# A second delta rule with a new order of work between chunk pairs, a prologue by halves, and an output by quarters

**Trace summary.** One profiled execution on the slowest core, in us unless ns is written; L12 is line 12 of the kernel. 1 busy time (PEld: TensorE's weight loads), 2 busy tenths in 40 slices (PEclk: granted clock), 3 DMA queues, 4 the chain that ended last, 5 costly groups with the idle time before them and its releaser, 6 DMA issues. The chain is left out here.

```text
span 3340.9 us, 61822 instructions
## 1 busy us (share of the span) xinstructions
PE 3005.6 (90%) x19853; PEld 1784.6 (53%) x19900; DVE 2094.8 (63%) x4572; ACT 1513.2 (45%) x2411; POOL 1965.1 (59%) x1260
## 2 busy tenths in 40 slices
PE   4799999999999779998899999999999778888788
PEld 2355555555555667764444444444444357777456
DVE  4577777777777552126767776777675366666652
ACT  2466666666666313325344444444444231112633
POOL 4478778778778320004788888888888425433500
PEclk8799999999999789998999999999999888888789
DMA  6755555555553010001000000000000000000300
GB/s 169 178 174 185 195 175 184 193 177 183 193 179 111 3 42 9 0 15 41 20 30 20 29 20 29 20 29 20 29 20 10 8 1 0 0 0 1 79 1 13
DMA packets 147586, 232.46 MB, mean 70 GB/s; under 512 B 16548, under 2 KB 85228, under 8 KB 147501
## 3 DMA queue, kind: packets, MB, share of 16 engines
q1 hardware_dynamic: 147500, 231.36, 21.7%
HBM read 147.80 MB, written 83.52 MB: 69 GB/s over the span
## 5 line engine op out<-in xcount | busy, mean ns | idle before, releaser
L438 POOL TENSOR_TENSOR sb_a_acc<-sb_a_acc,sb_a_PT 128x1024 f32<-128x1024 f32 x252 | 596.7, 2368 | 38.0 <-ACT sb_a_PT L516 31.7
L599 DVE TENSOR_REDUCE sb_a_mx<-ps_a_A 128x1 f32<-128x512 f32 x768 | 506.3, 686 | 97.3 <-PE ps_a_A L759 92.2
L516 ACT ACTIVATE sb_a_PT<-ps_a_SC 128x1024 f32<-128x1024 f32 (+1 forms) x416 | 425.7, 1023 | 309.3 <-PE ps_a_SC L782 280.6
L1674 POOL TENSOR_TENSOR sb_a_acc<-sb_a_acc,sb_a_PT 128x512 f32<-128x512 f32 (+2 forms) x384 | 487.5, 1270 | 37.2 <-ACT sb_a_PT L1770 10.5
L1770 ACT ACTIVATE sb_a_PT<-ps_a_SC 128x1024 f32<-128x1024 f32 (+2 forms) x256 | 234.3, 916 | 564.3 <-PE ps_a_SC L2049 330.7
L2068 PE MATMUL ps_a_PV<-sb_a_PT,sb_a_XN 128*128 128x512 f32 (+2 forms) x896 | 435.6, 603 | 2.2 <-ACT sb_a_PT L1770 0.7
L1863 DVE TENSOR_REDUCE sb_a_mx<-ps_a_A 128x1 f32<-128x512 f32 x384 | 256.6, 679 | 280.3 <-PE ps_a_A L2024 240.1
L2049 PE MATMUL ps_a_SC<-sb_a_QX,sb_a_XT 128*128 128x512 f32 (+1 forms) x832 | 396.7, 596 | 0.1
L759 PE MATMUL ps_a_A<-sb_a_KS,sb_a_QS 97*128 97x512 bf16 x768 | 301.2, 393 | 24.1 <-DVE sb_a_QS L591 18.3
L782 PE MATMUL ps_a_SC<-sb_a_QS,sb_a_KS 105*128 105x128 bf16 (+1 forms) x3328 | 256.8, 220 | 13.4 <-DVE sb_a_QS L613 13.4
L793 PE MATMUL ps_a_PV<-sb_a_PT,sb_a_V 128*32 128x256 f32 (+1 forms) x3328 | 266.7, 392 | 0.4 <-issue 0.3
(11 more groups left out here) (530 smaller groups left out, 5902.3 us busy)
## 6 DMA issues: line engine op xcount, KB each, us to landing
sb_a_C<-in_ctx_dram SPq DMA_DIRECT2D x64, 768.0 KB
a_KD<-sb_a_K SPq DMA_DIRECT2D x192, 256.0 KB, 4.1
sb_a_KS<-a_KD SPq DMA_DIRECT2D x256, 192.0 KB
a_KD<-sb_a_K SPq DMA_DIRECT2D x192, 144.2 KB, 2.6
sb_a_KS<-a_KD SPq DMA_DIRECT2D x256, 108.2 KB
sb_a_QP<-a_QD SPq DMA_DIRECT2D x6, 384.0 KB, 16.4
sb_a_dn<-n_L_ffn_expert_down_dram SPq DMA_DIRECT2D x1, 2048.0 KB, 15.1
a_QD<-sb_a_PT SPq DMA_DIRECT2D x3, 512.0 KB, 3.0
```

Of the source, the lines that this page charges most:

```text
L438: pool.tensor_tensor(acc[:, :], first[:, :], PT[slot(a, j)][:, :], ALU.add).then_inc(s["acc"], 1)
L516: act.activation(PT[slot(a, j)][0:n, :], SC[(a + j) % 2][0:n, :], ACT.Exp).then_inc(s["exp"], 1)
L599: v.tensor_reduce(mx[:, p, c:c + 1], A[u % 2][:, :], AXX, ALU.max).then_inc(s["am"], 1)
L1674: pool.tensor_tensor(acc[a][0:m, :], first, PT[u % 4][0:m, HQ * i:HQ * i + HQ], ALU.add).then_inc(s["acc"], 1)
```

**Starting point.**

| what | us |
|---|---|
| time, median of 3 (lowest to highest) | 3337.82 (3337.78 to 3339.6) |
| the profiled execution: its time / its span | 3342.74 / 3340.9 |
| PE busy / DVE / ACT / POOL over the span | 3005.6 / 2094.8 / 1513.2 / 1965.1 |
| second delta rule, its first instruction of VectorE on `XX` (L1031) to its last `x` | 2723.39 to 3100.92 |
| one pair there, from one first level to the next (2862.75 to 2910.52) | 47.8 |
| PE granted clock, mean of the span | 0.947 |

**Reference program.**

```python
x = x + L0_xattn(layernorm(x), ctx, ctx, mask); x = x + L0_attn(layernorm(x)); x = x + L0_ffn(layernorm(x))
x = x + L1_xattn(ctx, layernorm(x));            x = x + L1_attn(layernorm(x)); x = x + L1_ffn(layernorm(x))

def L1_attn(x):                                   # x: 32 x 64 x 128
    xc, zc = split(swapaxes(x @ W_in, 1, 2), 2)
    xs = swapaxes(silu(dwconv(xc, conv_x_w, conv_x_b)), 1, 2); zs = silu(dwconv(zc, ...))
    q, k, v, g = xs @ W_q, xs @ W_k, xs @ W_v, xs @ W_g      # H = 4 heads, DK 24, DV 48
    gk = -exp(A_log) * softplus(xs @ W_gk + dt_bias); beta = sigmoid(xs @ W_b + b_b)
    q, k = l2norm(q), l2norm(k)
    for t in range(64):                                      # per head
        S = S * exp(gk[t]); u = beta[t] * (v[t] - k[t] @ S)
        S = S + outer(k[t], u); o[t] = q[t] @ S
    o = o * rsqrt(mean(o * o) + eps) * g_norm_w * silu(g)
    return concat([o @ W_so, swapaxes(zs, 1, 2)]) @ W_out
```

**Modification.**

1. Second delta rule, between pairs. Before, VectorE after the last level made the next pair's decay input (`spread`), the old pair's scaling, the copy of its output, then the mask, the product, the factor beta, the first part, `QL` and `XX` of the next. After: beta times mask is made in advance into a tile of its own (`strengths`, after level 1); `spread` stands before the last level; `gates` multiplies the decays by it in one operation; the copy of the output goes to ScalarE; TensorE sums the decays before the old pair's value product, and forms the next pair's key products ahead of the old pair's last product.
2. Its prologue. TensorE starts with the norm and no longer waits for all weights; convolution and SiLU run in two halves; the gate columns of the projection have a PSUM bank and products of their own, so that softplus is computed while the other projections run; half of the unit scaling goes to GpSimd, a zero fill to ScalarE.
3. The first delta rule uses the same `strengths`, `gates`, `vector`.
4. Setup and first attention: `negdiag` and the load of `boB` move from setup into the attention; the bias rows are stored before the waits on weights; the queries are split, written and reloaded for the first 512 columns on their own, ahead of the second half of the first batch's keys.
5. The store stage goes; each quarter of `x` is stored inside the last stage once it is ready, the last one from two queues.

```diff
+    def strengths(self, v, s, i, beta):
+        for a in range(2):
+            v.tensor_tensor(self.SB[a], self.k.SU[:, :].unsqueeze(1).to_broadcast([P, 4, P]), beta[a]..., ALU.mult).then_inc(s["sb"], 1)
+    def gates(self, v, s, i):
+        for a in range(2):
+            wait(v, s["lt"], 2 * i + a + 1)
+            wait(v, s["sb"], 2 * i + a + 1)
+            v.tensor_tensor(self.E[a][:, :, :], self.LT[a][:, :, :], self.SB[a], ALU.mult).then_inc(s["gl"], 1)
-    def vector(self, v, s, i, beta):
+    def vector(self, v, s, i, read):
...
-            v.tensor_tensor(self.E[a][:, :, :], self.PP[a][:, 0, :, :], self.E[a][:, :, :], ALU.mult).then_inc(s["gm"], 1)
-            v.tensor_tensor(self.E[a][:, :, :], self.E[a][:, :, :], beta[a].unsqueeze(2).to_broadcast([P, 4, P]), ALU.mult)\
+            v.tensor_tensor(self.E[a][:, :, :], self.PP[a][:, 0, :, :], self.E[a][:, :, :], ALU.mult).then_inc(s["e"], 1)
...
             def pair(i, more):                                  # VectorE
-                core.vector(v, s, i, [t[:, :] for t in beg])
-                core.levels(v, s, i, 1, 3)
+                core.vector(v, s, i, "oo")
+                core.levels(v, s, i, 1, 2)
+                if more:
+                    ahead(i + 1)
+                core.levels(v, s, i, 2, 3)
                 if more:
                     front(i + 1)
-                core.levels(v, s, i, 3, LEVELS)
+                core.levels(v, s, i, 3, 4)
...
+                core.levels(v, s, i, 4, 5)
                 if more:
                     spread(i + 1)
+                core.levels(v, s, i, 5, LEVELS)
+                if more:
+                    core.gates(v, s, i + 1)
...
-                    v.tensor_copy(OA[:, bass.ds(g, 1), :]..., core.W[a][:, :, 0:DV]).then_inc(s["oc"], 1)
...
             def pair(i, more):                                  # TensorE
-                ... key products of pair i
                 core.solve(pe, s, i, 1, 3)
                 if more:
                     front(i + 1)
                 core.solve(pe, s, i, 3, LEVELS)
+                if more:
+                    core.sums(pe, s, i + 1)
                 ... W = XX @ vg
                 if more:
-                    core.sums(pe, s, i + 1)
+                    products(i + 1)
                 ... W = QL @ ug
...
+            for h in range(2):                                  # prologue, VectorE
+                r = slice(B // 2 * h, B // 2 * h + B // 2)
+                v.wait_ge(s["xzc"], 2 * h + 2)
+                ... the four taps of this half
...
+                if n % 8 == 0:                                  # prologue, TensorE
+                    pe.wait_ge(s["sl0"], n // 8 + 1)
+                    for m in range(n, n + 8):
+                        mm = pe.matmul(GA[:, m, :], XS[:, 0, P * m:P * m + P], Wp[:, AO:W3], start=True, stop=True)
...
+            pieces(0)                                           # first attention, SyncE
+            stack(0, 0, 0)
             sp.wait_ge(s["qw"], 48)
-            spread(0, 8 * T, s["ldq0"])
+            spread(*SPANS[0], s["ldq0"])
+            stack(0, 0, 1)
+            pieces(1)
...
+            for c in range(NT // 4):                            # last stage, SyncE
+                wait(sp, s["ax"], 4 * E8 * (c + 1))
+                for q in range(Q4 if c < NT // 4 - 1 else Q4 // 2):
+                    sp.dma_start(by_token[q][:, 4 * c:4 * c + 4, :], k.x[B * q:B * q + B, 4 * c:4 * c + 4, :]).then_inc(s["out"], 16)
```

More of the change, by code:

```diff
@@ L283, in stage_xattn0 @@
     NU = 26
+    SPANS = ((0, 8 * T), (8 * T, B * T))
     PTILE = 10
@@ L366, in stack, with pieces @@
                     sp.dma_start(KS[a][0:96, w, lo:hi], KD[a][:, 16 * w:16 * w + 16, lo:hi]).then_inc(s[f"kd{a}{g}"], 16)
+            def pieces(h):
+                lo, hi = SPANS[h]
+                for n, ready in enumerate((1, 3, 4)):
+                    sp.wait_ge(s["q3"], 4 * h + ready)
+                    sp.dma_start(QD[n][:, lo:hi], (Q1, Q2, Q3)[n][:, lo:hi]).then_inc(s["qw"], 16)
             def spread(lo, hi, sem):
@@ L386, in _ @@
             load(2, 0)
+            sp.dma_start(k.boB[:, :], d["L0_xattn_bo"].partition_broadcast(P)).then_inc(s["ldb"], 16)
             for g in range(2):
                 spill(0, 0, g)
[L389 to L393, removed]
+            pieces(0)
+            stack(0, 0, 0)
             sp.wait_ge(s["qw"], 48)
-            spread(0, 8 * T, s["ldq0"])
+            spread(*SPANS[0], s["ldq0"])
+            stack(0, 0, 1)
+            pieces(1)
             for g in range(2):
@@ L398, in _ @@
                 stack(1, 1, g)
-            spread(8 * T, B * T, s["ldq1"])
+            sp.wait_ge(s["qw"], 96)
+            spread(*SPANS[1], s["ldq1"])
             load(3, 1)
@@ L421, in _ @@
             norm_pool(k, pool, s["n"])
+            pool.memset(k.negdiag[:, :, :], 0.0).then_inc(s["ng"], 1)
+            for n, base in enumerate((-97, 0)):
+                pool.wait_ge(s["ng"], n + 1)
+                pool.affine_select(out=k.negdiag[:, :, :], in_=k.negdiag[:, :, :], compare_op=ALU.not_equal, fill=-1.0,
+                                   base=base, pattern=[[-1, 8], [0, P]], channel_multiplier=1).then_inc(s["ng"], 1)
+            pool.wait_ge(s["ng"], 3)
+            pool.memset(k.negdiag[96:97, :, :], 1.0).then_inc(s["ng"], 1)
+            pool.wait_ge(s["ng"], 4)
             def third(b, c):
@@ L658, in _ @@
                 residue(0, c)
[L659 to L666, removed]
+            for h, (lo, hi) in enumerate(SPANS):
+                q, q1, q2, q3 = (t[:, lo:hi] for t in (QT, Q1, Q2, Q3))
+                v.wait_ge(s["qc"], (1, NT // 4)[h])
+                v.tensor_copy(q1, q).then_inc(s["q3"], 1)
+                v.wait_ge(s["q3"], 4 * h + 1)
+                v.tensor_tensor(q, q, q1, ALU.subtract).then_inc(s["q3"], 1)
+                v.wait_ge(s["q3"], 4 * h + 2)
+                v.tensor_copy(q2, q).then_inc(s["q3"], 1)
+                v.wait_ge(s["q3"], 4 * h + 3)
+                v.tensor_tensor(q3, q, q2, ALU.subtract).then_inc(s["q3"], 1)
             for c in range(4):
@@ L916, in __init__ @@
         self.mask = k.SU if same_mask else k.U
+        self.SB = [k.hT[:, 512 * a:512 * a + 512].rearrange("p (u t) -> p u t", t=P) for a in range(2)]
         self.T1 = [k.ps(f"{tag}_T1{a}", [P, 4, P], F32, ctx) for a in range(2)]
@@ L1010, in vector, with scores @@
         for a, g in gs:
+            wait(v, s[read], g - 1)
             v.tensor_tensor(self.QL[a][:, :, :], self.LT[a][:, :, :], bc(self.mask), ALU.mult).then_inc(s["ql"], 1)
+        def scores(a, g):
+            wait(v, s["ql"], g + 1)
+            v.tensor_tensor(self.QL[a][:, :, :], self.PP[a][:, 1, :, :], self.QL[a][:, :, :], ALU.mult).then_inc(s["qm"], 1)
+        scores(*gs[0])
+        for a, g in gs:
+            wait(v, s["p0"], g + 1)
+            v.tensor_tensor(self.XX[a][:, 0, :, :], bc(k.ident), self.PP[a][:, 0, :, :], ALU.subtract).then_inc(s["xx"], 1)
         for a, g in gs:
@@ L1014, in vector @@
             v.tensor_tensor(self.XX[a][:, 1, :, :], bc(k.ident), self.Em[a][0][:, :, :], ALU.subtract).then_inc(s["x1"], 1)
[L1015 to L1019, removed]
+        scores(*gs[1])
     def levels(self, v, s, i, lo=1, hi=LEVELS):
@@ L1225, in _ @@
                 core.spread(v, s, i, [t[:, :] for t in ldg])
-                core.vector(v, s, i, [t[:, :] for t in beg])
+                core.strengths(v, s, i, [t[:, :] for t in beg])
+                core.gates(v, s, i)
+                core.vector(v, s, i, "oq")
                 core.levels(v, s, i)
@@ L2258, in _ @@
                 act.activation(PR[:, n, 0:512], b0, ACT.Copy).then_inc(s["pjc"], 1)
-                act.activation(PR[:, n, 512:W3], b1[:, 0:W3 - 512], ACT.Copy).then_inc(s["pjc"], 1)
-                if n % 4 == 2 and n > 4:
-                    root(n // 4 - 1)
-            root(3)
[L2264 to L2270, removed]
+                act.activation(PR[:, n, 512:AO], b1[:, 0:AO - 512], ACT.Copy).then_inc(s["pjc"], 1)
+                if n == 9:
+                    act.wait_ge(s["g1"], 3)
+                    act.activation(t2[:, :, :], t1[:, :, :], ACT.Abs).then_inc(s["g2"], 1)
+                    act.wait_ge(s["g2"], 1)
+                    act.activation(t2[:, :, :], t2[:, :, :], ACT.Exp, scale=-1.0).then_inc(s["g2"], 1)
+                    act.activation(beta[:, :, :], beta[:, :, :], ACT.Exp, scale=-1.0).then_inc(s["g3"], 1)
+                    act.activation(alog[:, :], alog[:, :], ACT.Exp).then_inc(s["g3"], 1)
+                if n in (10, 11, 14):
+                    root((10, 11, 14).index(n))
+            root(3)
+            act.wait_ge(s["l2"], 4)
             def front(i):
@@ L2294, in pair @@
                     core.decays(act, s, i + 1)
+                for a in range(2):
+                    g = 2 * i + a
+                    wait(act, s["oo"], g + 1)
```

(45 more changed lines are left out.)

158 lines of the change are left out of this document (67 added, 91 removed).

**After the run.** Change in run time: -1.8%.

| what | before | after |
|---|---|---|
| time, median (lowest to highest), us | 3337.97 (3337.78 to 3339.6), 4 runs | 3280.91 (3276.56 to 3282.51), 4 runs |
| ratio after / before, 95% interval | | 0.9822 (0.981 to 0.9834) |
| profiled execution: time / span | 3342.74 / 3340.9 | 3282.51 / 3280.8 |
| PE granted clock, mean of the span | 0.947 | 0.957 |

What follows compares the result with a forecast made beforehand. The prediction took the second delta rule to be bound by the chain through a pair, not one engine. Its terms, 60 + 15 + 7 + 4 + 2 = 88 us, were taken as 84, giving 3254 us, range 3228 to 3284.

Steps and rivals of the forecast that it cites:

- the pair term: Second delta rule, between pairs: about 14 us left of 22.8, 8 to 9 less at each of seven boundaries, 60 us.
- the work moved into the levels fits in their waits: Second delta rule's levels: about 4 us of VectorE work per pair moves in and fits its waits for TensorE.
- The prologue: Second delta rule before its first level: 12 us net, plus 3 us in the shorter first pair; 15 in the sum.
- The projections: Second delta rule's prologue: with convolution and SiLU by halves, projections start some 6 us earlier.
- The tail: Prologue, last projection copy to first gate operation, 18 us: shrinks by about 8 us with softplus under the projections.
- The first pair: Second delta rule, first pair: shorter, giving 3 us more beyond the prologue's 12 us net.
- The first queries: Kernel start, where VectorE idles 24.91 us until they land: sending them ahead should give 5 us, though queues are busy.
- The lighter setup: Kernel start: the lighter setup should give 2 us.
- The store: Kernel end, 8.0 us from store's issue to span's end: storing three quarters earlier leaves about 4 us; 4 in the sum.
- The first delta rule: First delta rule: gains 2 us.
- The 4 us of allowance for delayed levels: Whole forecast: 84 us taken instead of the summed 88, since some inserted work may delay a level.
- The other side: Rival: inserted operations delay levels, new transfer order delays first attention, whole gain eaten, 3345 us; chance of slower 0.02.

**Why the kernel became faster, and by less than forecast.**

**The main cause: the new order between the pairs of the second delta rule.** It was stated as the main cause, and is shown. With the old order put back in the changed kernel, and all else of the change kept, the time is 3327.45 us; with the new order 3280.91. That is 46.5 of the 57.1 us. In the traces the seven stretches from a pair's last level to the next pair's first sum to 150.25 us before, 150.22 with the old order put back and 99.77 with the new one. What left the stretch is VectorE's work and waiting for other pairs: the decay input, the output's copies with their waits for TensorE (1.96 and 0.53 us where the old order was put back) and the factor beta (1.28 us). The masks did not leave it: the multiplication by beta times mask takes the place of the one by the mask, two operations of 0.69 us.

**A part of that gain came by TensorE's clock, which the forecast does not mention.** In the kernel before, TensorE waited 2.65 us for VectorE in each of these stretches, ahead of its product of the masked part, and its granted clock fell to the lower of its two levels (0.50, 1.2 GHz) until into the first level's products; the seven stretches stood at 0.76 to 0.84. In the kernel after this wait is gone and the longest left there is 1.38 to 1.46 us. The clock stayed at the upper level (1.00, 2.4 GHz) in six stretches and fell in one, which is the longest of the seven (0.89, 15.63 us). The first level's first product, 16 matmuls, took up to 3.79 us before, 2.37 after, and 3.63 in that one. From its start to VectorE's subtraction passed 5.28 to 6.68 us before, 42.8 in the seven; after, 4.14 to 4.20 us and once 5.50, 30.6 in the seven. So 12.2 of the 50.5 us saved between pairs lie in the products of the first level. The traces show this part and the clock beside it; no run changes the clock alone. The other 38.3 us lie ahead of it (14.95 us in most stretches before, 10.14 after).

**The step that failed most: the pair term, 60 us forecast, 46.0 measured.** The forecast took one boundary of 22.8 us, subtracted about 14, and multiplied by seven. The 14 was nearly right (13.40 to 15.63, mean 14.25), though not for all of its reasons: half of the masks was to leave the stretch and didn't, and TensorE was said to be mostly waiting there, while the trace has it busy for 16.9 of the 22.8 us; the operations that give 14 are not listed, so how much of the agreement is luck stays open. The 22.8 was one of the two longest: the seven were 20.23, 21.49, 22.85, 22.84, 20.51, 21.62 and 20.71, mean 21.5. These two had a convolution tap of GpSimd beside them, which cost 1.35 us each; with all taps moved ahead of the pairs in the old kernel no boundary was above 21.7 us, and the copy that had taken 1.66 us took 0.23. Almost all the rest of the spread, 20.2 to 21.6 us, is the time that the first level's products took at the lower clock level. Against seven times 22.8 the mean takes 9.4 us off the gain.

**That the work moved into the levels fits in their waits held for six pairs of eight.** There the levels take 25.0 us as against 24.9 (25.5 in the last pair of both kernels), though VectorE is busy in them for 18.6 us instead of 14.5. In two pairs `spread` fell beside a tap of GpSimd and took 4.75 us instead of 1.28, which lengthened the levels to 27.0 us. VectorE and GpSimd in the kernel after:

```profile
2852.35 4.75 DVE L1004 TENSOR_TENSOR sb_a4c_E<-sb_U,sb_a_ldg 128x512 f32<-128x512 f32 x2
2857.02 1.27 DVE L1057 TENSOR_TENSOR sb_a4c_XX<-sb_a4c_XX,ps_a4c_PP 128x512 f32<-128x512 f32 x2
```
```profile
2847.70 4.54 POOL L2264 TENSOR_TENSOR sb_a_XS<-sb_a_XS,sb_a_SQ 128x2048 f32<-128x2048 f32 x1
2852.34 5.94 POOL L2268 TENSOR_SCALAR sb_a_SQ<-sb_a_ZP,sb_a_cw 128x2048 f32<-128x2048 f32 x1
```
The last level's subtraction (2857.02) stands behind `spread` in VectorE's order and had to wait for it. All told the levels took 4.5 us more: 50.5 us saved at the boundaries minus 4.5 is 46.0. The specifications in the Trainium skill, GPSIMD Engine Reference, section 1 (Specifications), say that GpSimd shares its SBUF interfaces with VectorE, with contention for instructions of VectorE that have two SBUF inputs or run in a two-port mode; this case's trace agrees, since `spread` reads two SBUF tensors and stretched from 1.28 to 4.75 us.

**The prologue, 15 us forecast, 7.1 measured** (6.7 with the old pair order put back). Three steps:
- The projections were to start 6 us earlier. They start 3.4 us earlier in the stage's time (28.5 us after its start instead of 31.9), because the products of the gate columns for eight of the 16 tiles now stand ahead of them, 3.55 us together at a granted clock of 0.50, behind a wait of TensorE of 3.11 us. Those of the other eight take 1.90 us, at 1.00. ScalarE now loads two tables of 1.28 us among its copies instead of one. At the last projection copy nothing is left of the gain: 54.4 us after the stage's start instead of 54.1. The forecast counted table loads and left out the price of the gate products.
- The tail was to be 8 us shorter, since softplus runs under the projections. From the last copy to the first gate operation it went from 18.1 to 12.0 us, 6.1 less. Right in kind.
- The first pair was to give 3 us. From its first gate operation to its first level it went from 15.1 to 13.8 us, 1.3 less.

**The first queries, 5 us forecast, nothing measured.** Sent on their own they land in time for VectorE to start 11.75 us earlier, at 61.17. With the queries sent in one piece again in the changed kernel the masks start at 71.81, but TensorE goes on with the context at 127.37 instead of 127.52, the first attention ends at 1106.21 instead of 1106.74, and the time is 3281.69 us against 3280.91. The forecast priced a wait of VectorE at the start; what sets the pace there is the transfers. Two stretches of the changed kernel; behind each window's length stand the busy us (and count) of PE, PEld, DVE, ACT and POOL, then the granted clock, the transfer engines' share and GB/s:

```profile
60.00:96.00 36.00, 28.08 (x133) 10.31 (x134) 25.54 (x43) 9.47 (x14) 10.99 (x14) 0.64 0.51 180
96.00:128.00 32.00, 3.39 (x35) 2.38 (x33) 2.54 (x4) 2.75 (x5) 9.44 (x7) 0.61 1.00 155
```
In the second stretch the transfer engines are fully busy, and no compute engine is busy for more than 9.4 of the 32 us. Moving the largest reload back only moved the wait: from TensorE (28.61 to 3.78 us) to VectorE (37.19 us) when it was awaited at the same place, and to TensorE's keys (16.58 us) when it was awaited later. In that last form batch 2 began 22.8 us earlier, and batch 4 at the same time as without it.

**The small terms.** The lighter setup was forecast with 2 us: VectorE's first norm begins at 10.25 us instead of 13.57, and 3.0 us is all that is left at the first attention's end. The store: 4 us forecast, 4.6 measured (from the last `x` to the end 3.7 us instead of 8.3). The first delta rule: 2 us forecast, 0.7 measured. The stretches behind the pairs took 1.6 us more.

The terms summed to 88 us, of which 84 were taken; the span shrank by 60.1 and the medians by 57.1. The pairs missed by 14, the prologue by 8, the first queries by 5. The 4 us of allowance for delayed levels was the size of what they did cost.

The other side, 3345 us, had the levels and the first attention eat the whole gain. The levels took back 4.5 us, and the first attention took back only what the early queries had gained.

**What to carry to other kernels.**

When a saving is multiplied by the number of rounds, read all the rounds: here one of seven stood for the rest and was one of the two longest, for a reason (another engine's long operation beside it) that comes and goes. A wait early in a stage is worth something only if what it waits for isn't in a queue with all that follows; compare the busy share of the transfer engines in the stretch behind it. When products are split off to start a side chain early, count them as a delay of the main chain, since they stand ahead of it. And read the granted clock of a stretch before and after: here a quarter of what the stretches between pairs gained lies in products that stood at the lower level before and at the upper one after.

**What the runs showed of the hardware that was not expected.**

- The same products of TensorE cost about twice as much at the lower clock level: the gate columns of eight tiles took 3.55 us at a granted clock of 0.50 and those of the other eight 1.90 us at 1.00. In the kernel before the clock fell between every two pairs, behind a wait of 2.65 us; in the kernel after, with 1.46 us as the longest wait there, it fell in one of seven such stretches.
- A short copy of VectorE next to a long GpSimd operation took 1.66 us in place of 0.23, and a `spread` of two 128x512 products 4.75 us in place of 1.28. In the kernel before the copy ended at 2889.25, and GpSimd's tap at 2889.22. With all taps ahead of the first pair, VectorE was busy for 80.6 us between the stage's start and the first level in place of 53.3.
- With the transfer engines' share at 1.00, 32 us moved only 155 GB/s on average, and much of that stretch about 120; in its last few slices, at a share of 0.9, up to 396 GB/s went through. A full share is not a full bandwidth. The transfer view of the kernel after, 96 to 128 us in 40 slices:

```profile
DMA  4379999999999999999999999999899998899999
GB/s 126 124 191 226 89 102 97 115 119 97 97 111 127 119 115 108 138 111 115 115 134 123 111 104 134 119 123 123 123 131 142 150 131 100 182 294 393 382 396 376
```
- A stretch that neither the change nor any edit touched, from the end of the first expert layer to the start of the second delta rule, took 1138.3 us in the profiled execution before, 1138.7 after, 1138.4 with only the reload moved back and 1138.2 with the queries in one piece, but 1136.5 with the reload moved and awaited later, 1131.5 with the old pair order and 1131.8 with the taps ahead of the pairs. The granted clock goes with it. In the two of 1131.5 and 1131.8 it rose from 0.50 to 1.00 some 12 us after the stretch's start; in the other five it rose after 21 to 22 us, and some 270 us after the start it read 0.83 over 10 us, where the two stand at 1.00. The first row maxima of that attention came 41.5 and 41.7 us after the start in the two, 44.9 to 45.6 in the five. Why the clock differs between executions of the same instructions stays open. With the old pair order the six runs spread from 3316.44 to 3330.01. So differences of 7 us between variants, as with the reload moved and awaited later (3273.99 against 3280.91), say nothing without the stretch where they arise.
